# Reordering the head of a fused convolution kernel: loads, first image's weights and second image's statistics

### Which function is being tuned?

```python
def _L0_conv_ref(x, w_route, b_route, w_experts, bn_gamma, bn_beta, bn_mean, bn_var):
    pooled = jnp.mean(x, axis=(2, 3))
    routing = jax.nn.sigmoid(pooled @ w_route.T + b_route)
    ...   # y: 3x3 convolution of x with each of the 4 experts
    out = jnp.einsum('beohw,be->bohw', y, routing)
    inv = bn_gamma / jnp.sqrt(bn_var + BN_EPS)
    out = out * inv[None, :, None, None] + (bn_beta - bn_mean * inv)[None, :, None, None]
    return jax.nn.silu(out)
...
x = x + _L0_conv_ref(_gn(x), ...)       # _gn: group norm, 32 groups of 4 channels
x = x + _L1_conv_ref(_gn(x), L1_conv_W) # 3x3 convolution with sign(W)
return x
```

### What was edited?

The experts' weights are laid out in memory with the taps in the order centre, left, right and the experts inside a tap; they are loaded in four parts instead of three rows, the middle row's centre tap by itself and ahead of image 1. On VectorE the first pooled column and the top rows of image 0 come ahead of image 1's statistics, whose second half comes behind the mixes of parts 0 and 1; the mixes of parts 2 and 3 come ahead of image 1's transforms. On TensorE the 7 dummies behind image 1's group mean go, the 16 ahead of it become 26, and the taps and the small products are interleaved anew. ScalarE's first mixes move ahead of the image 1 work likewise. The diff, cut to its core:

```diff
-DIRECT_PARTS = ((G1, (1,)), (G1, (0, 2)), (G0, (0, 1, 2)), (G2, (0, 1, 2)))
+DIRECT_PARTS = ((G1, 0, 1), (G1, 1, 3), (G0, 0, 3), (G2, 0, 3))
...
-WARM = (40, 8, 15, 16, 7)
+WARM = (40, 8, 15, 26)
...
-        we = sb("we", [C, E, K, KCO])
+        we = sb("we", [C, K, K, E, C])
...
+            def load_part(part):
+                slot, a, b = DIRECT_PARTS[part]
+                sp.dma_start(we[:, slot, a:b, :, :], w_experts[:, SLOT_ROW[slot], a:b, :, :]) \
+                  .then_inc(we_loaded[part], 16)
...
             sp.dma_start(prm[:], params).then_inc(prm_loaded, 16)
+            load_part(0)
             load(1)
-            load_row(G1, 1)
-            load_row(G0, 0)
-            load_row(G2, 2)
+            load_part(1)
+            load_part(2)
+            load_part(3)
...
             warm(WARM[3])
+            direct_part(0, 0, 0)
+            direct_part(0, 0, 1)
+            direct_part(0, 1, 0, slice(0, 1))
             group_mean(1)
-            warm(WARM[4])
-            direct_part(0, 0, 0)
+            direct_part(0, 1, 0, slice(1, 2))
             group_var(1)
-            direct_part(0, 0, 1)
-            direct_part(0, 1, 0)
+            direct_part(0, 1, 1)
+            direct_part(0, 2, 0, slice(0, 1))
             route_logits(1)
-            direct_part(0, 1, 1)
-            direct_part(0, 2, 0)
+            direct_part(0, 2, 0, slice(1, 3))
+            direct_part(0, 2, 1, slice(0, 2))
             group_mean(2)
-            direct_part(0, 2, 1, slice(0, 2))
+            direct_part(0, 2, 1, slice(2, 3))
+            direct_part(0, 3, 0, slice(0, 1))
             group_var(2)
-            direct_part(0, 2, 1, slice(2, 3))
-            direct_part(0, 3, 0)
+            direct_part(0, 3, 0, slice(1, 3))
             direct_part(0, 3, 1)
...
             mix_first_part(0, 0)
+            normalise_rows(0, H // 2 + 1, H)
             mix_first_part(0, 1)
+            mix_first_part(0, 2)
             deviations(1)
-            normalise_rows(0, H // 2 + 1, H)
-            mix_first_part(0, 2)
+            mix_first_part(0, 3)
             variance(1)
             bias(1, IN)
             pooled_plane(1)
             normalise(1)
-            mix_first_part(0, 3)
             routing(1)
...
             first_variance()
+            first_pooled()
+            top_rows()
             dve.wait_ge(x_loaded[1], 16)
             part_stats(1, 0)
-            first_pooled()
-            part_stats(1, 1)
-            top_rows()
-            aggregate(1)
-            columns(1)
             for part in range(2):
                 for x in (1, 2, 3):
                     mix_part(part, x)
-            mix_part(2, 1)
+            part_stats(1, 1)
+            aggregate(1)
+            columns(1)
+            for x in (1, 2, 3):
+                mix_part(2, x)
+            bn_factor()
+            mix_part(3, 1)
+            bn_scales()
+            mix_part(3, 2)
             pool_routes(1)
-            mix_part(2, 2)
-            mix_part(2, 3)
-            bn_factor()
-            bn_scales()
+            mix_part(3, 3)
+            bn_offset()
             all_rows(1)
-            bn_offset()
-            mix_part(3, 1)
             inner_rows(1)
-            mix_part(3, 2)
             transform_minus(1)
-            mix_part(3, 3)
             transform_plus(1)
...
-        "w_experts": lay(np.transpose(np.asarray(L0_conv_w_experts), (2, 3, 0, 4, 1))),
+        "w_experts": lay(np.transpose(np.asarray(L0_conv_w_experts), (2, 3, 4, 0, 1))[:, :, list(KX_ORDER)]),
```

More of the change, by code:

```diff
@@ L37 @@
 KX_ORDER = (1, 0, 2)
-DIRECT_PARTS = ((G1, (1,)), (G1, (0, 2)), (G0, (0, 1, 2)), (G2, (0, 1, 2)))
+KX_PLACE = {kx: n for n, kx in enumerate(KX_ORDER)}
+DIRECT_PARTS = ((G1, 0, 1), (G1, 1, 3), (G0, 0, 3), (G2, 0, 3))
+SLOT_ROW = {G0: 0, G1: 1, G2: 2}
 TAP_ORDER = (4, 3, 5, 1, 0, 2, 7, 6, 8)
@@ L66, in build @@
     out_v = out.rearrange("b c h w -> b c (h w)")
-    we_v = w_experts.rearrange("p k e x o -> p k e (x o)")
     x_quarters = x.rearrange("b c (s h) w -> b s c (h w)", s=QUARTERS)
@@ L166, in build @@
         x_loaded = {i: sem(f"x_loaded{i}") for i in range(1, B)}
-        we_loaded = [sem(f"we_loaded{g}") for g in range(K)]
+        we_loaded = [sem(f"we_loaded{part}") for part in range(len(DIRECT_PARTS))]
         ws_loaded = sem("ws_loaded")
@@ L283, in kernel_part, with expert_part, expert, nine @@
         def kernel_part(u, part):
-            g, taps = DIRECT_PARTS[part]
-            row = u[:, g, :].rearrange("p (k n) -> p k n", k=K)
-            return row[:, taps[0]:taps[-1] + 1:max(taps[-1] - taps[0], 2) if len(taps) == 2 else 1, :]
+            slot, a, b = DIRECT_PARTS[part]
+            return u[:, slot, a * C:b * C].rearrange("p (k n) -> p k n", k=b - a)
+        def expert_part(e, part):
+            slot, a, b = DIRECT_PARTS[part]
+            return we[:, slot, a:b, e, :]
+        def expert(e):
+            return we[:].rearrange("p g k e n -> p (g k) e n")[:, :, e, :]
+        def nine(u):
+            return u[:].rearrange("p g (k n) -> p (g k) n", k=K)
+        def tap_weights(row, kx):
+            return row[:, KX_PLACE[kx] * C:(KX_PLACE[kx] + 1) * C]
         def direct_bank(i):
@@ L383, in load @@
                 sp.dma_start(img(i), x_v[i, :, :]).then_inc(x_loaded[i], 16)
-            def load_row(slot, row):
-                sp.dma_start(we[:, :, slot, :], we_v[:, row, :, :]).then_inc(we_loaded[slot], 16)
+            def load_part(part):
+                slot, a, b = DIRECT_PARTS[part]
+                sp.dma_start(we[:, slot, a:b, :, :], w_experts[:, SLOT_ROW[slot], a:b, :, :]) \
+                  .then_inc(we_loaded[part], 16)
             for q in (0, 2):
@@ L510, in direct_part @@
             def direct_part(i, part, half, some=slice(None)):
-                slot, taps = DIRECT_PARTS[part]
-                ky = {G0: 0, G1: 1, G2: 2}[slot]
+                slot, a, b = DIRECT_PARTS[part]
+                taps = KX_ORDER[a:b]
+                ky = SLOT_ROW[slot]
                 last = part == len(DIRECT_PARTS) - 1
@@ L524, in direct_part @@
                     mm = mm_(rows[:, r0 - half * (H // 2):r1 - half * (H // 2), c0:c1],
-                             U[i % RING][:, slot, kx * C:(kx + 1) * C],
+                             tap_weights(U[i % RING][:, slot, :], kx),
                              xn[i % RING][:, r0 + ky:r1 + ky, c0 + kx - 1:c1 + kx - 1],
@@ L533, in point @@
                     c0, c1 = reach(kx, 0, W, W)
-                    mm = mm_(bank[:, :, j, c0:c1], weights[:, kx * C:(kx + 1) * C],
+                    mm = mm_(bank[:, :, j, c0:c1], tap_weights(weights, kx),
                              V[t % 2][:, :, k, c0 + kx - 1:c1 + kx - 1], start=(n == 0), stop=(n == K - 1))
@@ L860, in mix @@
                     act.wait_ge(direct_ready, 2 * (i - RING + 1))
-                for g in range(K):
-                    act.wait_ge(we_loaded[g], 16)
-                activation(flat(U[i % RING][:]), flat(we[:, 0, :, :]), ACT.Copy,
+                for part in range(len(DIRECT_PARTS)):
+                    act.wait_ge(we_loaded[part], 16)
+                activation(nine(U[i % RING]), expert(0), ACT.Copy,
                            scale=route[:, i, 0:1]).then_inc(mix_first, 1)
@@ L867, in mix_first_part @@
                 act.wait_ge(route_ready, i + 1)
-                act.wait_ge(we_loaded[DIRECT_PARTS[part][0]], 16)
-                activation(kernel_part(U[i % RING], part), kernel_part(we[:, 0, :, :], part), ACT.Copy,
+                act.wait_ge(we_loaded[part], 16)
+                activation(kernel_part(U[i % RING], part), expert_part(0, part), ACT.Copy,
                            scale=route[:, i, 0:1]).then_inc(mix_first, 1)
@@ L1128, in mix_part @@
                 u = kernel_part(U[0], part)
-                v.scalar_tensor_tensor(out=u, in0=kernel_part(we[:, e, :, :], part), scalar=route[:, 0, e:e + 1],
+                v.scalar_tensor_tensor(out=u, in0=expert_part(e, part), scalar=route[:, 0, e:e + 1],
                                        in1=u, op0=ALU.mult, op1=ALU.add).then_inc(mixed, 1)
@@ L1138, in mix @@
                     dve.wait_ge(mixed, mixes_before(i) + e - 1)
-                v.scalar_tensor_tensor(out=flat(U[i % RING][:]), in0=flat(we[:, e, :, :]), scalar=route[:, i, e:e + 1],
-                                       in1=flat(U[i % RING][:]), op0=ALU.mult, op1=ALU.add).then_inc(mixed, 1)
+                v.scalar_tensor_tensor(out=nine(U[i % RING]), in0=expert(e), scalar=route[:, i, e:e + 1],
+                                       in1=nine(U[i % RING]), op0=ALU.mult, op1=ALU.add).then_inc(mixed, 1)
             def even_rows(i):
```

### Where does the old version spend its time?

The page is one execution under the profiler, slowest core; times in us unless marked ns, Lnnn a source line. Parts: engine busy times, 40 slices in busy tenths (PEclk is TensorE's granted clock), DMA queues, the critical chain, the costliest instruction groups (busy, mean ns, idle before and its releaser), DMA issues.

```text
span 276.8 us, 4115 instructions
## 1 busy us (share of the span) xinstructions
PE 267.2 (97%) x1336; PEld 183.2 (66%) x1336; DVE 255.8 (92%) x466; ACT 219.8 (79%) x450; POOL 54.4 (20%) x63
## 2 busy tenths in 40 slices
PE   7699989999999999999999999999999999999993
PEld 7444764857667584857667584857667584857663
DVE  5679979999999999999999999999999999996885
ACT  2458789897979989798989989798989987745870
POOL 3001011311203141311303141311314141210110
PEclk9779999999999999999999999999999999999999
DMA  7988953163554536264454436254554437273507
GB/s 216 394 316 290 322 182 76 78 114 114 78 153 60 99 91 127 82 97 134 76 152 62 94 88 129 89 94 133 78 153 57 95 90 133 85 123 107 76 2 152
DMA packets 11253, 35.20 MB, mean 127 GB/s; under 512 B 1248, under 2 KB 3424, under 8 KB 11232
## 3 DMA queue, kind: packets, MB, share of 16 engines
q0 software_dynamic: 4176, 15.21, 33.0%
q1 hardware_dynamic: 6624, 19.34, 18.9%
q10 hardware_dynamic: 432, 0.39, 0.4%
HBM read 11.34 MB, written 16.25 MB: 100 GB/s over the span
## 4 chain that ended last, share of the span: by engine, by line
PE 91%; DMA 3%; DVE 2%; ACT 1%; issue 1%; SPq 1%; POOL 0%; DVEq 0%; ACTq 0%
PE pc L569 41%; PE pa L534 14%; PE pb L534 14%; PE pe_ L534 13%; PE pd L524 6%; DMA we<-w_experts 3%; PE ps L504 1%; PE ps L508 1%; DVE U L1129 0%; PE pa L606 0%; POOL rstd L421 0%; PE pb L606 0%; DVE X L1354 0%; ACT hi L906 0%; SPq L389 0%
## 5 line engine op out<-in xcount | busy, mean ns | idle before, releaser
L1139 DVE SCALAR_TENSOR_TENSOR U<-we,route,U 128x1152 f32<-128x1152 f32 x45 | 63.6, 1413 | 0.6
L569 PE MATMUL pc<-hi,ws 128*128 128x496 f16 (+3 forms) x270 | 59.8, 375 | 0.8 <-ACT hi L906 0.8
L569 PE MATMUL pc<-lo,ws 128*128 128x496 f16 (+3 forms) x270 | 59.7, 375 | 0.0
L421 POOL TENSOR_TENSOR rstd<-ve,nhalf 128x2 f32<-128x2 f32 (+1 forms) x19 | 26.7, 1407 | 139.4 <-ACT ve L821 113.2
L569 PEld LDWEIGHTS pc<-hi,ws 128*128 128x128 f16 x270 | 26.4, 98 | 30.3 <-issue 1.2
L569 PEld LDWEIGHTS pc<-lo,ws 128*128 128x128 f16 x270 | 26.5, 102 | 27.8
L534 PE MATMUL pa<-V,UM 128*128 128x256 f32 (+1 forms) x180 | 41.7, 381 | 0.0
L534 PE MATMUL pb<-V,UM 128*128 128x256 f32 (+1 forms) x180 | 40.7, 376 | 0.1
L534 PE MATMUL pe_<-V,U 128*128 128x256 f32 (+1 forms) x180 | 40.6, 375 | 0.0
L534 PEld LDWEIGHTS pb<-V,UM 128*128 128x128 f32 x180 | 34.1, 190 | 5.4 <-issue 0.6
L534 PEld LDWEIGHTS pe_<-V,U 128*128 128x128 f32 x180 | 34.1, 190 | 3.8
(11 more groups left out here) (165 smaller groups left out, 396.1 us busy)
## 6 DMA issues: line engine op xcount, KB each, us to landing
X<-x SPq DMA_DIRECT2D x15, 512.0 KB, 5.1
out<-X SPq DMA_DIRECT2D x15, 512.0 KB, 2.6
out<-ev POOLq DMA_DIRECT2D x15, 512.0 KB, 5.5
X<-y POOLq DMA_DIRECT2D x14, 512.0 KB, 4.5
we<-w_experts SPq DMA_DIRECT2D x3, 768.0 KB, 10.0
ws_raw<-w_sign SPq DMA_DIRECT2D x1, 576.0 KB, 12.5
out<-X SPq DMA_DIRECT2D x1, 384.0 KB, 2.8
X<-x SPq DMA_DIRECT2D x2, 128.0 KB, 2.8
```

The source lines that it names most:

```text
L421: g.tensor_tensor(rstd[:, c, a:b], ve[:, c, a:b], nhalf[:, a:b], ALU.pow).then_inc(rstd_ready, 1)
L569: mm = mm_(rows[:, r0 - first // W:r1 - first // W, c0:c1], ws[:, tap * C:(tap + 1) * C], plane((hi, lo)[part], i)[:, r0 + ky - 1:r1 + ky ...
L1139: v.scalar_tensor_tensor(out=flat(U[i % RING][:]), in0=flat(we[:, e, :, :]), scalar=route[:, i, e:e + 1], in1=flat(U[i % RING][:]), op0=AL ...
```

### What were the times without the change?

| | us |
|---|---|
| time, median of 3 runs (lowest to highest) | 275.0 (274.39 to 276.09) |
| profiled execution: span | 276.8 |
| PE busy in it | 267.2 (97%) |
| DVE busy | 255.8 (92%) |
| ACT busy | 219.8 (79%) |

### Faster or slower?

About level: a run takes 0.34% less time than it did.

| | before | after |
|---|---|---|
| time, median of 20 runs each (us) | 274.94 (273.95 to 279.24) | 274.13 (273.84 to 274.62) |
| profiled execution: time beside span (us) | span 276.8 | 273.91, span 272.1 |
| mean granted clock of the profiled execution | 0.988 | 0.998 |

The ratio of the times is 0.9966, with a 95% interval of 0.995 to 0.9983 (executions over 1.5% above the fastest of their kernel are left out of it): a gain of 0.3%, or 0.8 us by the medians. Forecast were 2.3 us.

What follows compares the result with a forecast made beforehand. The prediction took TensorE and VectorE, meeting at image 1's first point products, to bound the head. Between 2.9 us there and 1.7 us on image 0's chain it took 2.3: 275.0 - 2.3 = 272.7 us, between 271.2 and 276.2.

Steps and rivals of the forecast that it cites:

- The sum 1.2 + 1.7 = 2.9 us: At image 1's point products: TensorE's 1.2 us plus 1.7 us counted on VectorE let them start up to 2.9 us earlier.
- The mechanism of the clock: Ahead of the first tap: idle TensorE lost its clock; holding it takes a half tap from 2.04 to 0.85 us.
- TensorE alone: Between first tap and image 1's point products: TensorE could come forward by only 1.2 us before VectorE's weights limit it.
- the end of the second minus row, 29.8 us: On VectorE: the last weights image 1's point products need first are delivered at 29.27 + 0.55 = 29.8 us.
- the 1.7 that were counted: On VectorE: faster taps shorten waits for small products and mixes fill 1.88 us idle before image 1's pooled column; 1.7 us.
- the forecast was 11.4: At the first, centre tap: it can start near 11.4 us, after image 1's first statistics and three small mixes.
- the chain over image 0's residual and second normalisation: Chain through image 0's residual and second normalisation: it can come forward by 1.7 us.

### Why the predicted gain came out three times too large

**The cause of the measured outcome.** The change moved the median by 0.8 us, from 274.94 to 274.13, because most executions of the kernel before had little of the predicted loss to give back. Of 54 executions of it whose clock is known, 41 kept the clock (mean 0.996 or more) and took 274.59 us in the median; the other 13 had a lower one (0.988 to 0.994) and took 275.5 to 278.6 us. All 20 after the change kept it. So the change saves about 0.46 us (274.59 to 274.13) in an execution that keeps its clock. That is a rough size: the kept-clock median of before itself was 274.31, 274.60 and 274.62 us in three sets of runs. The rest, some 0.35 us of the median, is that the long executions are gone; it is a difference between sets too, as the clocks of the 20 runs with the median of 274.94 are not known. The spread shows the change better than the median: 273.95 to 279.24 us before, 273.84 to 274.62 after.

**The step that failed.** The prediction took one trace for the kernel: VectorE waited 2.08 us for image 1, TensorE 2.29 us for the first pooled column, TensorE lost its clock in that idle time (0.57 granted in 10 to 15 us), and VectorE idled 1.88 us ahead of image 1's pooled column. All of it was true of that execution, but its time was near 278.6 us (an estimate: its span of 276.8 plus the 1.8 us by which time and span differ after), where the median was 275.0. The prediction then took 2.3 us off 275.0, a time that did not contain them. In a second trace of the unchanged kernel, which took 274.6 us, the same four read 0.43 us, 0.64 us, no loss (1.00 granted) and 0.92 us. The first tap came at 11.24 us, not 12.76, and image 1's point products at 27.17, not 31.06. The sum 1.2 + 1.7 = 2.9 us, by which these products should come forward, measured 0.36 (27.17 to 26.81). The profile page held the warning: its span of 276.8 us lay above the highest of the three times then known, 276.09.

**The mechanism of the clock was right, and the runs show it.** The prediction held that TensorE's idle time ahead of the first tap had cost it its clock and that dummies up to the taps would hold it. With image 1 loaded behind the middle row's weights, so that it landed late, the kernel before took 278.91 us: in its trace TensorE idled 2.32 us and was then granted 0.50, which is 1.2 of its 2.4 GHz, over 10 to 15 us, and all four executions had a lower mean clock. With 32 more dummies in the gap it kept its clock in ten of ten. The kernel after without its 26 dummies idled 2.19 us, lost clock in nine of ten and took 275.67 us, 1.5 us more than with them. So the dummies do what the prediction asked of them. The Trainium skill's page "TensorE: Matmul & The Clock Gate" (Part 1: The HAM clock gate) says that the clock is set by how busy the array has recently been; these three runs agree.

**The pooled column alone is not the cure.** With only the column and the top rows moved ahead of image 1's statistics, four executions of ten still lost clock, and the median was 275.04 us, no better than before. In its trace, of an execution that kept its clock, TensorE next waited 0.95 us for image 1's group mean; that this wait is longer in the four is not seen. In the full change the taps stand ahead of that product.

**TensorE, not VectorE, set when the point products began.** The prediction reasoned that TensorE alone could bring image 1's point products forward by 1.2 us, and that beyond this VectorE, which makes their weights, must come forward too. In a second trace of the unchanged kernel and in the trace after, both with the clock kept, the products did not wait for VectorE. From the first tap to the products TensorE is busy without a gap, for 15.93 us in the second trace of before and for 16.35 us after (busy time in the order PE, PEld, DVE, ACT, POOL):

```profile
11.24:27.17 15.93, 15.93 (x46) 7.95 (x47) 14.80 (x30) 12.66 (x26) 1.74 (x2) 1.00 0.94 342
```

```profile
10.46:26.81 16.35, 16.35 (x49) 8.00 (x49) 15.92 (x34) 12.86 (x28) 1.56 (x2) 1.00 0.89 337
```

The kernel waits for these weights row by row. The prediction took the end of the second minus row, 29.8 us, where the first product needs only the first, 28.80 + 0.55 = 29.35 in its trace. That first row ended at 26.88 in the second trace of before and at 26.66 after, 0.29 and 0.15 us ahead of the products:

```profile
26.33 0.55 DVE L1159 TENSOR_TENSOR UM<-even,U 128x384 f32<-128x384 f32 x1
```

```profile
26.11 0.55 DVE L1182 TENSOR_TENSOR UM<-even,U 128x384 f32<-128x384 f32 x1
```

So VectorE was near to being the limit, and it came forward by only 0.22 us. Between image 0's variance and the end of the second minus row its busy time was, before and then after:

```profile
6.60:27.35 20.75, 19.02 (x89) 10.55 (x87) 18.55 (x42) 15.06 (x35) 2.29 (x3) 1.00 0.96 351
```

```profile
6.66:27.13 20.47, 19.35 (x93) 10.66 (x91) 18.83 (x42) 15.35 (x35) 2.11 (x3) 1.00 0.91 350
```

VectorE idles 2.20 us before (20.75 less 18.55) and 1.64 after (20.47 less 18.83): 0.56 us won, not the 1.7 that were counted. Before, VectorE could begin image 1's statistics while GpSimd still worked at image 0's reciprocal root; now the pooled column stands first and waits 0.74 us for that root. The work itself measures 0.28 us more.

**What brought the first tap forward, and what it lost.** The first tap came 0.78 us earlier than in the second trace of before (11.24 to 10.46; the forecast was 11.4). Before, ScalarE's first mix waited for the middle row's weights, which land as one load; after, with the centre tap loaded by itself, it began 0.84 us earlier and did not wait:

```profile
9.54 0.80 ACT L869 ACTIVATE U<-we,route 128x128 f32<-128x128 f32 x2 [0.64 <-DMA we<-w_experts]
```

```profile
8.70 0.40 ACT L892 ACTIVATE U<-we,route 128x128 f32<-128x128 f32 x1
```

Loading these weights ahead of image 1 is not what gains: with image 1 loaded first instead, the kernel after took 274.11 us, the same. What loading the centre tap by itself is worth, apart from the new order of VectorE's work, no run separates.

The 0.78 us at the tap became 0.36 at the products, because TensorE's stretch between them is 0.42 us longer (15.93 to 16.35). New in it is image 1's group mean, which stood ahead of the first tap before and now waits for statistics that stand behind six mixes; it takes 0.24 us of the chain of waits after:

```profile
10.46 2.79 PE pd L545 x6
13.24 0.24 PE pc L505 x2
```

That is over half of the 0.42 us; the rest was not followed further.

**One term came from elsewhere.** The prediction let the chain over image 0's residual and second normalisation come forward by 1.7 us. At image 0's second convolution, behind that chain, the lead is 0.71 us, before and then after:

```profile
36.54 3.97 PE pc L569 x18
```

```profile
35.83 3.97 PE pc L590 x18
```

The spans of these two traces differ by the same 0.7 us (272.8 to 272.1). Most of the step from 0.36 to 0.71 is one GpSimd instruction, 0.98 us before and 0.70 after; the last section has it.

### What carries over to other kernels?

Before costing a change from a trace, set that execution's span and mean clock beside the median of the times: a wait or a fallen clock that only the long executions have is hardly in the median, and removing it narrows the spread more than it lowers the median. Where a wait for a load can leave TensorE idle, dummies that reach to the first real product hold the clock and are worth trying by themselves, but they must not outlast the wait that they fill (with 32 more ahead of the logits product the first tap came 0.5 us later). And where two engines meet, look in a usual execution for the one that is waited for, and count the idle time and the work that the new order adds ahead of the meeting point, not only what it fills.

### What did the runs show of the hardware that was not expected?

The order of two loads moved the first tap by under 0.1 us (10.46 us with the centre tap's weights ahead of image 1, 10.37 with them behind it), and the load of image 1 in the kernel before let VectorE go at 7.19 us in one execution and at 8.90 us in another. What sets that is open.

The GpSimd power on 2 elements a partition in image 0's second normalisation took 0.98 to 0.99 us in all five traces of before and its variants, where it starts 0.01 to 0.02 us ahead of a VectorE instruction with two SBUF operands; it took 0.70 us in the three traces of after and its variants, where it starts 0.18 us or more ahead. The second trace of before, then after:

```profile
34.24 0.98 POOL L421 TENSOR_TENSOR rstd<-ve,nhalf 128x2 f32<-128x2 f32 x1 [11.40 <-ACT ve L821]
34.26 0.41 DVE L1220 SCALAR_TENSOR_TENSOR outer<-sums 128x256 f32<-128x256 f32 x1
```

```profile
33.82 0.70 POOL L441 TENSOR_TENSOR rstd<-ve,nhalf 128x2 f32<-128x2 f32 x1 [9.74 <-ACT ve L844]
34.00 0.42 DVE L1243 SCALAR_TENSOR_TENSOR outer<-sums 128x256 f32<-128x256 f32 x1
```

The Trainium skill's page "SBUF — State Buffer" (SBUF: two separate sides) says that a GpSimd instruction that reads SBUF and a VectorE instruction with two SBUF inputs share one pair of ports, which the first to start holds for the whole instruction while the other waits. The traces fit that if GpSimd comes to its operands a little after its recorded start, which no trace shows. The 0.28 us lie on the chain of waits; no run changed this overlap by itself, so the cause is not shown.
